# Attention matmuls that write the two partition halves take turns

## The diff under test

In all three functions the loop over the two halves becomes the innermost one, so that consecutive matmuls write different halves of the partitions. In the values and the scores the three terms of the split product become an outer loop. The matmuls, their operands and their number are the same.

```diff
             def values(c):
...
                 for b in range(NB):
                     t = slice(b * SEQ, (b + 1) * SEQ)
-                    for odd in range(2):
-                        out = m("v")[odd * SEQ:odd * SEQ + SEQ, b * SEQ:(b + 1) * SEQ]
-                        w = [watt[:, part, 2 * P:3 * P].rearrange("p (n o k) -> p n o k", o=2, k=DK)[:, :, odd, :]
-                             for part in range(2)]
-                        last = split_mm(out, (cx["C"]["hi"][:, t], cx["C"]["lo"][:, t]), w)
+                    for term, (x, part) in enumerate((("hi", 0), ("hi", 1), ("lo", 0))):
+                        for odd in range(2):
+                            last = pe.matmul(m("v")[odd * SEQ:odd * SEQ + SEQ, b * SEQ:(b + 1) * SEQ],
+                                             cx["C"][x][:, t], w[part][odd], start=(term == 0), stop=(term == 2))
             def scores(c, p, part):
...
-                for half in range(2):
-                    t = slice((2 * p + half) * SEQ, (2 * p + half + 1) * SEQ)
+                at = part * 4 * SEQ
+                for term, (qs, k) in enumerate(((c_qh, 0), (c_qh, 1), (c_ql, 0))):
                     for q in (2 * part, 2 * part + 1):
                         rows = slice(32 * q, 32 * q + 32)
-                        at = part * 4 * SEQ
-                        last = split_mm(SC[p][half * SEQ:half * SEQ + SEQ, q % 2, at:at + 4 * SEQ],
-                                        (c_qh[rows, t], c_ql[rows, t]), (c_km[rows, 0, :, t], c_km[rows, 1, :, t]))
+                        for half in range(2):
+                            t = slice((2 * p + half) * SEQ, (2 * p + half + 1) * SEQ)
+                            last = pe.matmul(SC[p][half * SEQ:half * SEQ + SEQ, q % 2, at:at + 4 * SEQ],
+                                             qs[rows, t], c_km[rows, k, :, t], start=(term == 0), stop=(term == 2))
             def weighted(c, p):
...
-                for half in range(2):
-                    for h in range(HEADS // 2):
-                        pair = head_pair(h)
-                        o = pair * 2 * V9
+                for h in range(HEADS // 2):
+                    pair = head_pair(h)
+                    o = pair * 2 * V9
+                    for half in range(2):
                         last = pe.matmul(o_bank(p)[half * SEQ:half * SEQ + SEQ, o:o + 2 * V9],
```

More of the change, by code:

```diff
@@ L1714, in values @@
                 take(BANK["v"], c_v_ready, c + 1)
+                w = [[watt[:, part, 2 * P:3 * P].rearrange("p (n o k) -> p n o k", o=2, k=DK)[:, :, odd, :]
+                      for odd in range(2)] for part in range(2)]
                 for b in range(NB):
                     t = slice(b * SEQ, (b + 1) * SEQ)
-                    for odd in range(2):
-                        out = m("v")[odd * SEQ:odd * SEQ + SEQ, b * SEQ:(b + 1) * SEQ]
-                        w = [watt[:, part, 2 * P:3 * P].rearrange("p (n o k) -> p n o k", o=2, k=DK)[:, :, odd, :]
-                             for part in range(2)]
-                        last = split_mm(out, (cx["C"]["hi"][:, t], cx["C"]["lo"][:, t]), w)
+                    for term, (x, part) in enumerate((("hi", 0), ("hi", 1), ("lo", 0))):
+                        for odd in range(2):
+                            last = pe.matmul(m("v")[odd * SEQ:odd * SEQ + SEQ, b * SEQ:(b + 1) * SEQ],
+                                             cx["C"][x][:, t], w[part][odd], start=(term == 0), stop=(term == 2))
                 last.then_inc(c_vp_ready, 1)
```

## What the kernel has to compute

```python
x = x + tanh(g_xattn[0]) * experts8_top2(layernorm(x), ctx)        # stage A
x = x + tanh(g_ffn[0])   * experts32_top8_and_shared(layernorm(x)) # stage B
x = x + tanh(g_xattn[1]) * attention(layernorm(x), ctx, ctx)       # stage C
x = x + tanh(g_ffn[1])   * ternary_ffn(layernorm(x))               # stage D

def attention(x_q, x_k, x_v):            # per sequence of 64 tokens
    Q = heads(x_q @ W_Q + b_Q); K = heads(x_k @ W_K + b_K); V = heads(x_v @ W_V + b_V)
    attn = softmax(Q @ K.T / sqrt(8))
    return concat(attn @ V) @ W_O + b_O
```

## The kernel as it stood

| | before |
|---|---|
| time, median of 3 runs | 894.49 us (892.4 to 894.83) |
| the profiled execution, time and span | 898.39 us, 896.5 us |
| TensorE matmul (PE) busy | 713.6 us, 80% |
| TensorE weight load (PEld) busy | 505.9 us, 56% |
| VectorE (DVE) busy | 607.9 us, 68% |
| ScalarE (ACT) busy | 503.8 us, 56% |
| GpSimd (POOL) busy | 455.7 us, 51% |
| mean granted TensorE clock | 0.889 of full |
| chain that ended last, by engine | PE 47%, DVE 27%, issue 9%, POOL 7%, ACT 5% |
| of it line 1776 (weighted sums) | into ps_out 4%, into ps_misc 4% |

### Profiler output for the unedited kernel

The page is one execution under the profiler, slowest core; times in us unless marked ns, Lnnn a source line. Parts: engine busy times, 40 slices in busy tenths (PEclk is TensorE's granted clock), DMA queues, the critical chain, the costliest instruction groups (busy, mean ns, idle before and its releaser), DMA issues.

```text
span 896.5 us, 20637 instructions
## 1 busy us (share of the span) xinstructions
PE 713.6 (80%) x7452; PEld 505.9 (56%) x7452; DVE 607.9 (68%) x1362; ACT 503.8 (56%) x913; POOL 455.7 (51%) x445
## 2 busy tenths in 40 slices
PE   6047898993298888997997998899799799987863
PEld 6046777772154555654664675576466466666562
DVE  4994887762368587697578679758867866764520
ACT  2746775661363654764673676567477467564423
POOL 6548775733565682493286178248518416524022
PEclk9999999997598997998799899889889989986556
DMA  9413552352100000000000000001000000000000
GB/s 309 160 54 84 153 160 72 78 65 56 27 2 21 16 19 8 13 16 10 1 25 21 5 24 21 8 1 31 19 3 25 1 2 11 16 2 14 1 12 12
DMA packets 32098, 35.34 MB, mean 39 GB/s; under 512 B 5152, under 2 KB 26144, under 8 KB 31232
## 3 DMA queue, kind: packets, MB, share of 16 engines
q1 hardware_dynamic: 27456, 24.71, 9.0%
q0 software_dynamic: 4544, 9.32, 4.8%
HBM read 24.70 MB, written 9.31 MB: 38 GB/s over the span
## 4 chain that ended last, share of the span: by engine, by line
PE 47%; DVE 27%; issue 9%; POOL 7%; ACT 5%; DMA 3%; ACTq 0%; SPq 0%; DVEq 0%; POOLq 0%
PE ps L1528 8%; PE ps L1529 7%; PE ps L1530 7%; PE ps_out L1776 4%; PE ps_misc L1776 4%; PE ps L1756 4%; DVE b_act L1378 3%; DVE b_su L1374 2%; PE ps L1684 2%; DVE stage L1237 2%; ACT a_r L843 2%; POOL b_al L636 2%; PE ps_out L1528 2%; POOL stage L685 2%; PE ps_out L1530 2%
## 5 line engine op out<-in xcount | busy, mean ns | idle before, releaser
L636 POOL TENSOR_TENSOR b_al<-b_act,b_ah 128x512 f16<-128x512 f32 x136 | 157.8, 1163 | 118.8 <-ACT b_ah L891 118.0
L1374 DVE TENSOR_TENSOR b_su<-ps,b_silu 128x512 f32<-128x512 f32 x128 | 88.1, 688 | 58.0 <-ACT b_silu L884 36.8
L884 ACT ACTIVATE b_silu<-ps 128x512 f32<-128x512 f32 x136 | 80.5, 592 | 77.1 <-PE ps L1530 76.2
L663 POOL DMA_INDIRECT a_rows<-x_rows,slot_token x78 | 93.6, 1200 | 47.2 <-issue 17.9
L891 ACT ACTIVATE b_ah<-b_act 128x512 f16<-128x512 f32 x136 | 85.0, 625 | 35.0 <-DVE b_act L1378 33.0
L1528 PE MATMUL ps_out<-wdn,b_ah 128*128 128x128 f16 x544 | 102.2, 224 | 1.6 <-POOL b_al L636 1.3
L1529 PE MATMUL ps_out<-wdn,b_ah 128*128 128x128 f16 x544 | 101.7, 224 | 0.0
L1530 PE MATMUL ps_out<-wdn,b_al 128*128 128x128 f16 x544 | 101.4, 223 | 0.0
L1378 DVE TENSOR_TENSOR b_act<-ps,b_su 128x512 f32<-128x512 f32 x128 | 88.5, 692 | 16.4 <-POOL b_al L636 9.0
L1684 PE MATMUL ps<-b_cT,sel 128*128 128x512 f16 x128 | 51.7, 404 | 47.4 <-DVE b_act L1378 45.9
L685 POOL DMA_INDIRECT stage<-y_slots,idx_u x64 | 61.7, 964 | 35.4 <-DMA y_slots<-a_y 23.4
(11 more groups left out here) (313 smaller groups left out, 2138.8 us busy)
## 6 DMA issues: line engine op xcount, KB each, us to landing
y_slots<-a_y SPq DMA_DIRECT2D x39, 128.0 KB, 1.9
stage<-a_w SPq DMA_DIRECT2D x2, 1024.0 KB, 11.2
x_rows<-a_rows SPq DMA_DIRECT2D x8, 256.0 KB, 2.3
cxC_f<-ctxT SPq DMA_DIRECT2D x8, 256.0 KB, 3.0
out<-a_r SPq DMA_DIRECT2D x8, 256.0 KB, 2.4
a_rows<-x_rows,slot_token POOLq DMA_INDIRECT x78
a_r<-ctxT SPq DMA_DIRECT2D x1, 1024.0 KB, 5.5
cbuf<-ctxT SPq DMA_DIRECT2D x1, 1024.0 KB, 9.8
```

What stands on the lines that cost most here:

```text
L636: pool.tensor_tensor(b_al[:, n % (LAG + 1), :], b_act[:, n % 2, :], b_ah[:, n % (LAG + 1), :], ALU.subtract).then_inc(b_al_ready, 1)
L663: pool.indirect_dma_start(a_rows[:, k % 4, h, :], None, x_rows, at)\
L884: act.activation(b_silu[:, n % 2, :], g_bank(n), ACT.Silu, scale=1.0 / WSCALE)\
L1374: TT(b_su[:, n % 2, :], u_bank(n), b_silu[:, n % 2, :], ALU.mult).then_inc(b_u_used, 1)
```

## A guess before measuring

The prediction took TensorE to bound the kernel where the change acts. The weighted sums alone would save about 32 us, three quarters of it counting, 24 to 25 us, giving 870 us, between 858 and 889.

## On the chip

Faster: a run takes 3.7% less time than it did.

The changed kernel takes 860.19 us (858.17 to 861.11) against 894.66 us of the kernel before in the same comparison: a ratio of 0.9627, 95% interval 0.9589 to 0.9666, or 34.5 us less. The forecast was 870 us, with a range of 858 to 889, so the measured time lies 2 us above the range's lower end.

The account below looks back on a forecast made before the run.

Parts of the forecast that it names:

- Values and scores gain nothing: Values and scores on TensorE: their records already stand in groups of two and four, halves overlap, so nothing gained.
- The weighted sums stand too far apart: Weighted sums: 16 records on one half before the other's first, too far to overlap; the one part that gains.
- Half of the time per record: Weighted sums: with full overlap of alternate halves, 63 ns a record becomes 32, and 1024 records save about 32 us.
- the one from the saved time to the kernel's: Whole kernel: three quarters of about 32 us count, 24 to 25 us, as vector and scalar steps come close to ending last.
- The way to the other side: Weighted sums: float32 loads don't overlap, each turn costs 6 ns on 1024 records, about 900 us; chance of slower 0.06.

## Review

### Why the kernel became faster, and where the prediction was right and wrong

**The main cause.** The float32 matmuls of the weighted sums, 16 in each of 32 calls, now write the lower and the upper 64 partitions in turn, and matmuls of the two halves overlap. From first to last start the 32 calls took 62.1 us before and 31.6 us after, and the kernel went from 894.7 to 860.2 us, 34.5 us less. With the weighted sums changed alone it took 858.3 us; with values and scores changed alone 893.5 us, a ratio of 1.000 to before.

**"Values and scores gain nothing" was right.** The prediction read it from records grouped in twos and fours. Before the change, the 48 matmuls of the values, issued as three on one half and then three on the other, took 0.88 us, and so they did after. A scores call has twelve matmuls, three for each of four tiles (a tile is a part of the array; here two groups of rows and two halves of the partitions). In the kernel before, the first matmuls of all four tiles start 10 ns apart, and only 103 ns later the second one of the first tile: the tenth matmul of the program starts before the second. TensorE thus started matmuls ahead of one that was for a tile already at work. The Trainium skill's page "TensorEngine Tiling (Array Packing)", in the section Tiling Modes, says that different tiles can load weights and multiply in parallel; the pairs 7 ns apart in the weighted sums agree. Its page "TensorE: Matmul & The Clock Gate", in Part 3, has matmuls start in strict program order. The records here differ, and the measurement decides.

**"The weighted sums stand too far apart" was right, and the reach can now be given.** The prediction had 16 records on one half as too far for the other to begin. With turns after eight matmuls on a half (16 records, two for each matmul) only four records of each half overlapped. With turns after four matmuls a call has three such places, and took 1.21 us instead of 1.62 or 0.90, and the kernel 868.2 us. So for these float32 matmuls the second half started four records early, no more, and a turn after each matmul overlapped all of them; turns after two weren't run.

**"Half of the time per record" was right.** The prediction had 63 ns a record become 32 and 1024 records save 32 us. The sum of all calls fell by 30.5 us, from 61 to 31 ns a record. At full clock alone it would be 16 x 0.72 + 16 x 0.63 = 21.6 us; the other 8.9 us come from calls that ran at half clock before, some of which run at full clock after, while the rest shrink by more than 0.72 us. The 63 ns was the mean of two calls of which the second ran in part at half clock, so the clock stood in that number without being named.

**The step that failed is the one from the saved time to the kernel's: it had no term for the clock.** The prediction let three quarters of the 32 us through, 24 to 25 us, since VectorE's and ScalarE's steps would come to end last, and put the effect on all other work of TensorE at nothing. The kernel gained 34.5 us. What the other engines took back was of the size forecast. Behind 345 us TensorE's idle time rose from 79.2 to 86.9 us, by 7.7, most of it at waits for VectorE. Before (waited for, us in total, times, longest):

```profile
PE ps L1684 <- DVE b_act L1378: 34.0, 25, 3.7
PE ps L1528 <- ACT w L917: 0.6, 1, 0.6
```

and after:

```profile
PE ps L1684 <- DVE b_act L1378: 39.0, 28, 3.7
PE ps L1528 <- ACT w L917: 3.3, 6, 0.6
```

But TensorE's work outside the weighted sums also became shorter, though the change gave it no less to do. Behind 345 us its busy time fell by 44.8 us (472.3 to 427.5), of which the weighted sums are 30.9 (68.2 to 37.3) and the rest is 13.9. TensorE ran at half clock for 98 us there instead of 149. The eight transposes behind the second sum show it, 1.90 us before and 1.04 after. So the sum is 30.9 plus 13.9, less 7.7, which is 37.1 us, the difference between the spans of the two profiled executions; the medians differ by 34.5. The term that was left out is the clock, and it outweighed the one that was counted. That the measured time still lies in the range of 858 to 889 us is owed to the range's width, not to the sum.

The eight traces of this case bear out that the rest is the clock. TensorE's busy time outside the weighted sums, behind 345 us, goes with the time at half clock: 407.4 us at 149 (before), 406.9 at 142 (only values and scores changed), 397.4 at 116 (every matmul of the sums issued twice), 395.1 at 102 (turns only in the first two sums of a chunk), 393.4 at 98 (the change), 393.1 at 99 (only the weighted sums changed), 391.5 at 89 (turns after four matmuls), 388.5 at 73 (half of the products left out). And of ten executions of the kernel with every matmul issued twice, the three with a granted clock of 0.908 took 892.4 to 893.2 us and the one with 0.897 took 904.6, with the same instructions.

Over all variants the kernel's time follows the summed time of the calls almost one for one. With half of the products left out (matmuls of 36 columns, not taking turns) the calls took 21.9 us and the kernel 849.1. With turns only in the first two sums of a chunk it was 45.0 and 873.2, with turns after four matmuls 38.9 and 868.2, with every matmul issued twice 66.4 and 899.2, with only values and scores changed 58.2 and 893.5, before the change 62.1 and 894.7. From one of these to the changed kernel the time moves by 0.97 to 1.25 of what the calls move by. The calls are those of one execution each and the times are medians, so this is no finer than the 4 us between the calls' sums in the last two.

**What stays open is why the clock recovered.** That both halves work at once isn't needed for it: the kernel with half of the products, one half after the other, had the least time at half clock, 73 us. Nor is it enough. With every matmul issued twice, in turns, a call took 1.84 us, more than before, and the kernel 899.2 us; its mean granted clock over ten executions had a median of 0.904, against 0.897 in 19 executions of the kernel before and 0.917 after. So with long calls most of the recovery was lost, and a part may be left (its profiled execution, one of its fastest, had 116 us at half clock and not 149). Shorter calls are what the kernels with more time at full clock have in common, but what in them decides isn't shown. The clock was never fixed or changed by itself in a run, so its 13.9 us are read from traces and not shown by a run of their own.

**The way to the other side** (loads of the two halves don't overlap, and turns cost 6 ns each, 900 us) didn't come: a pair of records, one of each half, takes the 58 to 59 ns that one record took before.

### What to carry to other kernels

Where matmuls write only 64 of the 128 partitions, let consecutive ones write different halves; here it paid for small float32 ones. Look at the starts of the records first: if they already come in close pairs, as the three-term products did here, little is to be expected of a new order. And count the clock as a term of its own when a stretch of small matmuls gets shorter: here the work behind it ran faster without any change to it, for 13.9 us.

### What the runs showed of the hardware

TensorE didn't always start matmuls in program order when they used different parts of the array: in the scores of the kernel before, the order of starts was the first, fourth, seventh and tenth matmul, 10 ns apart, and then the second. For float32 matmuls of 64 weight columns and 18 streamed ones, each leaves two records, which start 58 to 59 ns apart on one half, and the reach over to the other half was four records in the kernel before and in the one with turns after four. With 36 streamed columns, in the kernel with half of the products, both numbers were the same. The transposes of 128 x 128 in float32 took 0.13 us each at full clock and 0.24 at 1.2 GHz, and a call of the changed weighted sums 0.90 against 1.61 to 1.63 us, both 1.8 times as long.
